# The mask product of a windowed attention moved from GpSimd to VectorE, block by block

## The edit

The one mask product of 128 x 4608 per head on GpSimd becomes nine products of 128 x 512 on VectorE. Each is recorded right after the exponential of its block, inside the loop over the blocks; the second loop's header goes away, so the sum matmul (into `ps_s1`) and the value matmul (into `ps_av`) of a block are now recorded in the same loop, right after the block's mask product.

```diff
@@ -803,11 +803,11 @@
                               e.activation(prb[:, 512 * r:512 * r + 512], ps_sc[pp][:],
                                            AF.Exp),
                               reads=[Bf(f"p2sc{pp}")], writes=[prbB])
-                    Sd.op("pool", lambda e, g=g, prb=prb:
-                          e.tensor_mul(prb[:], prb[:],
-                                       sb["c_mwin"][:, 4608 * g:4608 * (g + 1)]),
-                          reads=[Bf("c_mwin")], writes=[prbB])
-                    for r in range(9):
+                        Sd.op("dve", lambda e, g=g, r=r, prb=prb:
+                              e.tensor_mul(prb[:, 512 * r:512 * r + 512],
+                                           prb[:, 512 * r:512 * r + 512],
+                                           sb["c_mwin"][:, 4608 * g + 512 * r:4608 * g + 512 * r + 512]),
+                              reads=[Bf("c_mwin")], writes=[prbB])
                         Sd.op("pe", lambda e, r=r, prb=prb:
                               e.matmul(ps_s1[:], sb["c_ones128"][:],
                                        prb[:, 512 * r:512 * r + 512],
```

## The program it belongs to

```python
scores = einsum('bhqd,bhkd->bhqk', q_c, k_c) * scale
scores = where(causal & (in_window | meta), scores, -inf)
attn   = softmax(scores, axis=-1)
chunk  = einsum('bhqk,bhkd->bhqd', attn, v_c)
```

## Where the time went without the edit

| | before |
|---|---|
| median of 3 runs | 9176.2 us (9119.2 to 9280.34) |
| profiled execution: its own time | 9289.57 us |
| its span, slowest core | 9288.0 us |
| PE (TensorE) busy | 5399.3 us, 58% |
| DVE (VectorE) busy | 1480.1 us, 16% |
| ACT (ScalarE) busy | 1252.2 us, 13% |
| POOL (GpSimd) busy | 1251.1 us, 13% |
| the mask product, L807: first to last start | 2025.2 to 4315.3 us |

### One profiled run, no edit

How to read it: one execution, slowest core, us unless ns; L and a number is a source line. 1 busy time by engine, 2 the same in 40 slices (tenths; PEclk the granted TensorE clock), 3 DMA queues, 4 the chain that set the end, 5 groups by cost and what they waited for, 6 DMA issues and landing times.

```text
span 9288.0 us, 53270 instructions; the slowest of 8 cores (9076.8 to 9288.0 us)
## 1 busy us (share of the span) xinstructions
PE 5399.3 (58%) x15497; PEld 1555.5 (17%) x15497; DVE 1480.1 (16%) x1664; ACT 1252.2 (13%) x1668; POOL 1251.1 (13%) x524
## 2 busy tenths in 40 slices
PE   6335445444554644645555544444446569898888
PEld 0010110100110100101111110100101123333333
DVE  1221221211111111111322210000101211101110
ACT  0110010112112122121011112221211000000000
POOL 2100000012223133132000001111111200000000
PEclk8665555556676766767667665665556667779999
DMA  8762342431341611514456660001002422233334
GB/s 262 217 200 65 95 149 69 144 95 54 97 123 50 171 52 50 168 53 113 122 160 174 184 185 0 14 0 32 14 0 73 136 53 48 50 100 91 59 67 124
DMA packets 1082130, 909.37 MB, mean 98 GB/s; under 512 B 730581, under 2 KB 859861, under 8 KB 1081839
## 3 DMA queue, kind: packets, MB, share of 16 engines
q1 hardware_dynamic: 945728, 681.14, 28.0%
q10 hardware_dynamic: 136120, 224.83, 6.9%
HBM read 676.81 MB, written 224.77 MB: 97 GB/s over the span
## 4 chain that ended last, share of the span: by engine, by line
PE 44%; DMA 20%; POOL 11%; ACT 10%; DVE 9%; issue 5%; ACTq 1%; SPq 1%; DVEq 0%; POOLq 0%
POOL p2prb L807 6%; PE p5u L1480 6%; PE p5g L1474 6%; PE p5g L1514 5%; DMA p1wqt<-wbf_wq 5%; ACT p2prb L803 4%; ACT p4prb L1187 3%; PE p1q L715 3%; POOL p4prb L1193 3%; DMA wbf_down_all<-p0wb 3%; PE p2s L812 3%; PE p4av L1204 3%; PE p2av L817 2%; PE p4sc L1181 2%; DVE p2rrow L824 2%
## 5 line engine op out<-in xcount | busy, mean ns | idle before, releaser
L1474 PE MATMUL p5g<-p5rms,p5wg 128*128 128x512 bf16 x2048 | 878.0, 429 | 65.0 <-ACT p5silu L1486 65.0
L1480 PE MATMUL p5u<-p5rms,p5wu 128*128 128x512 bf16 x2048 | 879.1, 429 | 55.6 <-DVE p5silu L1488 55.6
L807 POOL TENSOR_TENSOR p2prb<-p2prb,c_mwin 128x4608 bf16<-128x4608 bf16 x64 | 567.7, 8871 | 1341.0 <-ACT p2prb L803 1341.0
L715 PE MATMUL p1q<-p1ln,p1wqt 128*128 128x512 bf16 x1024 | 489.6, 610 | 294.6 <-DMA p1wqt<-wbf_wq 293.7
L812 PE MATMUL p2s<-p2prb,c_ones 128*1 128x512 bf16 x576 | 283.0, 491 | 636.0 <-POOL p2prb L807 636.0
L1514 PE MATMUL p5g<-p5hp,p5wd 128*128 128x512 bf16 x2048 | 490.8, 405 | 57.9 <-DVE p5oat L1520 50.2
L1198 PE MATMUL p0m<-p4prb,c_ones 128*1 128x512 bf16 x256 | 135.3, 529 | 639.4 <-POOL p4prb L1193 465.0
L824 DVE RECIPROCAL p2rrow<-p2srow 1x512 f32<-1x512 f32 x64 | 213.8, 3341 | 1546.0 <-ACT p2srow L822 1546.0
L503 ACT CAST p0wb<-p0wf 128x1024 bf16<-128x1024 f32 (+2 forms) x270 | 268.0, 993 | 1373.9 <-DVE p2xmf L860 407.2
L1193 POOL TENSOR_TENSOR p4prb<-p4prb,c_tri 128x1024 bf16<-128x1024 bf16 x128 | 270.6, 2114 | 1317.2 <-ACT p4prb L1187 1243.1
L1187 ACT ACTIVATE p4prb<-p4sc,c_bmla 128x1024 bf16<-128x1024 f32 x256 | 285.2, 1114 | 1205.2 <-PE p4sc L1181 1205.2
(11 more groups left out here) (216 smaller groups left out, 4569.6 us busy)
## 6 DMA issues: line engine op xcount, KB each, us to landing
p0wf<-gate_all SPq DMA_DIRECT2D x128, 512.0 KB
p0wf<-up_all SPq DMA_DIRECT2D x128, 512.0 KB
p0wf<-down_all SPq DMA_DIRECT2D x128, 512.0 KB
p1wqt<-wbf_wq SPq DMA_DIRECT2D x512, 64.0 KB
wbf_gate_all<-p0wb ACTq DMA_DIRECT2D x128, 256.0 KB
p2wo<-wbf_wo SPq DMA_DIRECT2D x64, 512.0 KB
wbf_up_all<-p0wb ACTq DMA_DIRECT2D x128, 256.0 KB
wbf_down_all<-p0wb ACTq DMA_DIRECT2D x128, 256.0 KB
```

What stands on the lines that cost most here:

```text
L715: e.matmul(ps_q[mi][:], wqt[wsl][:, 128 * mi:128 * mi + 128], ln0[lsl][:, lstr * c:lstr * c + 512], start=(c == 0), stop=(c == 15)),
L807: e.tensor_mul(prb[:], prb[:], sb["c_mwin"][:, 4608 * g:4608 * (g + 1)]),
L1474: Sd.op("pe", lambda e, c=c, qh=qh, wsl=wsl: e.matmul(ps_g[:, 512 * qh:512 * qh + 512], wg[wsl][:, 128 * c:128 * c + 128], rms2[:, 1024 * ...
L1480: Sd.op("pe", lambda e, c=c, qh=qh, wsl=wsl: e.matmul(ps_u[:, 512 * qh:512 * qh + 512], wu[wsl][:, 128 * c:128 * c + 128], rms2[:, 1024 * ...
```

## Timing with the edit

The kernel now needs 1.3% more time.

The kernel became slower: a median of 9348.96 us in 10 runs (9264.41 to 9469.97) against 9222.29 us before in 10 runs (9108.68 to 9304.4). The ratio is 1.0127, with a 95% interval of 1.0069 to 1.0185: 117 us of 9222, between 64 and 171 us. It is taken from undisturbed runs alone and so differs a little from the quotient of the two medians.

The account below looks back on a forecast made before the run. No engine saturated: each windowed-attention head was taken as a serial chain, its three stretches becoming nine rings. 9176 us before, plus 255 for the rings and 50 for a slower tail, gave about 9480 us, range 9270 to 9650.

Parts of the forecast that it names:

- The merged loop is a serial ring: Windowed attention, loop over nine blocks: TensorE, in order, cannot compute score r+1 until mask r is done; 2.96 to 3.36 us each.
- The second reason given for the ring, the shared buffer: Windowed attention's block loop: exponential r+1 waits for the matmuls reading block r, through one shared dependency buffer; no separate size.
- The size of the ring: One block of a windowed-attention head: 2.96 to 3.36 us, 3.12 with a 0.45 us product; nine take 26.6 to 30.2.
- The slower tail: End of each windowed-attention head, with the reciprocal: slows at the lower clock by about 0.8 us per head, 50 us.
- the 305 us forecast (255 + 50): Predicted loss over 64 windowed-attention heads: 255 us from rings adding 4 us per head, 50 us from the slower tail.
- the 24.1 that they replace: Three stretches of one head before: GpSimd product 9.01 us, sum and value matmuls 7.68, scores with exponentials 7.40.
- The guess of 0.45 us: One block's mask product on VectorE, put between a bf16 copy's 0.29 us and a float32 product's 0.69.
- The clock: TensorE in the windowed-attention heads: expected at the low clock, granted 0.50, with matmuls at 0.53 us.
- the prediction's strongest case for the other side: Steadier TensorE work raises the clock: ring 2.3 us, 220 us less, about 8960 us; faster by over 2% had 0.10.
- The chances: Whole kernel's time against before: faster by over 2% 0.10, within 2% 0.14, slower by over 2% 0.76.

## Review

### Why the forecast had the way right and the size wrong

**The cause.** Moving the mask product to VectorE is a gain, and merging the sum and value matmuls into the loop over the blocks costs more than this gain. In time per head: one large product on VectorE alone takes it from 29.80 to 23.51 us (8750.5 us against 9155.0 in all, 4.2% faster). Cutting it into nine, with the sum and value matmuls still in a loop of their own, gives 2.65 of that back (26.16 us, 8900.1 us): the exponentials then follow each other every 1.34 us in place of 0.74, each 0.15 us behind the product of the block before. That the one dependency buffer makes them take turns follows from the code; a kernel with two loops and a buffer for each block was not run. Merging the loops adds 6.11 (32.27 us). Sum: -6.29 + 2.65 + 6.11 = 2.47 us, 158 us for 64 heads; measured 117 us (64 to 171).

**The merged loop is a serial ring: right.** The prediction said that TensorE, in order, cannot compute the next score before the sum and value matmuls of the block are issued, and these wait for the mask. So the trace shows it: score, exponential, product, sum, value, then the next score, one such ring every 2.92 us. In the kernel before, scores and exponentials overlapped: nine took 7.40 us. With the sum and value matmuls put back into their own loop, and nothing else changed, a head fell from 32.27 to 26.16 us.

**The second reason given for the ring, the shared buffer: not binding.** It said that the exponential also waits for the matmuls that read the block before. With a buffer for each block the ring stayed at 2.92 us (ratio to before 1.0168, 1.009 to 1.0246). With the next score recorded ahead of the sum and the shared buffer kept, the ring fell to 2.49 us and the kernel to 9101.7 us (0.993 of before). Only then did the exponential wait for the value matmul.

**The size of the ring: the step that failed.** The forecast's sum for one ring was 0.59 + 0.60 + 0.45 + two matmuls at 0.53 + three hand-offs of 0.14 = 3.12 us. Measured: score to exponential 0.73 (as summed), exponential with hand-off 0.70 (0.74), product with hand-off 0.58 (0.59), sum matmul 0.51 (0.53), value matmul 0.40 (0.53). The largest error is the value matmul, put at 0.53 us: the next score needs no result of it and starts 0.40 us after its start, though its row shows a duration of 0.61. The duration of a matmul in a row of another stage was taken for the spacing. So the ring came out below the whole range given for it, 2.96 to 3.36 us. The 0.20 us per ring are 1.8 us per head, 115 us in all. The last ring of a head is also 0.27 us shorter than the rest (nine take 26.01 us, not 26.28), 17 us. The slower tail was put at 0.8 us and grew by 0.39 (5.75 to 6.14), 26 us. Of the 305 us forecast (255 + 50), 147 are left. An error of 7% in the ring could take that much because the forecast is a small difference of two large times: nine rings, 28.1 us together, against the 24.1 that they replace.

**The product's price.** The guess of 0.45 us, between a bf16 copy's 0.29 and a float32 product's 0.69, was good: 0.425. The whole 4608 columns in one product on VectorE, and a float32 product of 1024 columns in the kernel before:

```profile
L807 DVE TENSOR_TENSOR p2prb<-p2prb,c_mwin 128x4608 bf16<-128x4608 bf16 x64 | 163.7, 2558 | 445.8 <-ACT p2prb L803 445.8
...
L1266 DVE TENSOR_TENSOR p4t2c<-p4xm,p4sf_ 128x1024 f32<-128x1024 f32 x16 | 19.5, 1221 | 10.7 <-DMA p4xm<-xmid_d 8.1 <-DVE p4hc L1272 2.6
```

That makes (2558 - 425)/4096 = 0.52 ns per bf16 column, against (1221 - 685)/512 = 1.05 ns for float32; the 1024 columns have an operand in PSUM, and 512 columns take 685 ns with one there or with both in SBUF. The Trainium skill, "VectorE: DVE Perf Modes", section "The perf-mode tier table (the rule you actually need)", gives a bf16 `tensor_tensor` in SBUF twice the rate of a float32 one; the trace agrees.

**The clock: right, and worth more than it seemed.** The prediction expected the low clock in the ring; it was 0.50 of full speed in all of it, against 0.62 in the heads before. Three matmuls per block, put into TensorE's idle time, raised it to 0.87 and cut 4.63 us from each head, with the same useful work in the same order: 9043.8 us, 1.2% less than before. That is the prediction's strongest case for the other side (steadier TensorE work raises the clock and makes the ring 2.3 us). Its mechanism is real, for the ring at the high level is 2.28 us, but in the change by itself the clock stayed at 0.50. At the low clock the changed kernel's ring loses to the kernel before (32.27 against 29.80 us per head), at the higher one it wins (27.64); yet even then the merged loop is slower than nine products with two loops (27.64 against 26.16 us per head, 9043.8 against 8900.1 us), whose heads were granted only 0.63. So at least 1.48 of the 6.11 us come from the order and not from the clock: the merged loop had the higher clock of the two and still took that much longer. How the rest divides was not shown, because either remedy works through the same matmuls.

**The chances.** 0.76 stood on slower by over 2%; the measured 1.3% falls to the 0.14 put on within 2%, because of the size alone. The sum was held against 9176.2 us, the median of three runs; ten gave 9222.3. The range of 9270 to 9650 allowed 94 to 474 us more than 9176; the measured 117 us is near its low end, so that 9349 us lies in it shows its width and not a good sum.

### What to carry to other kernels

When a product moves to a faster engine, keep the order of the work on the other engines and look at the two edits apart: here the engine was worth -6.3 us per head, the cut into nine +2.7 and the merged loop +6.1. TensorE ran its matmuls in recorded order here, so what is recorded between two independent matmuls decided whether other engines could work meanwhile; recording the next score one step early took 0.43 us from every ring of 2.92. Where a forecast is the difference of two nearly equal times, a few per cent of one of them is most of the result. For the spacing of matmuls in a serial chain use the starts in a timeline, not the durations of rows.

### What the runs showed of the hardware that was not expected

Three matmuls per block that do nothing useful made the kernel 2.5% faster than without them (9043.8 us, 0.988 of before, against 1.013 of before): the granted clock in the heads went from 0.50 to 0.87. The Trainium skill, "TensorE: Matmul & The Clock Gate", section "What's actually happening", says that the throttled state is the default and that activity releases it; the runs agree, with 0.50 before these matmuls were added and 0.87 after. Six in place of three brought no more (9058.9 us, 0.87): the lower level comes back behind the tail, and the first ring of a head, 2.92 us with three, took about 3.5 us with six.

A score matmul's result reached ScalarE 0.73 us after the matmul's start at the granted 0.50 and 0.48 us after it at 1.00, so all but 0.01 us of the ring's gain from 2.92 to 2.28 us lies in the three parts that hold a matmul.
